# Batch 0's projections, split and logits placed as events among the norm's tiles

## The edit

The opening becomes events of stage -2. Batch b's norm, transposes, copy, row store and logits are put at steps around 2b; the projections and rope of batch 0, the gate's scaling, and the sum and cut of batch 0 (on VectorE in place of GpSimd) stand among them, and the second root, the ranks and the routing follow. The transposed rows are stored behind the loads of the first stacks. The fills of the second pair of stacks move to the "clear" event, which waits for all normed rows. Some small operations of VectorE change from tensor_scalar to tensor_tensor or scalar_tensor_tensor with broadcast constants. Logits and ranks get other PSUM banks, the wait for the routing moves from batch 0's row-maximum products to its first transposed scores, and five products whose results nobody reads stand ahead of the first transposes.

```diff
@@ -59,7 +59,7 @@
 XBUF, FBUF, HBUF, WBUF = 7, 3, LAG, LAG + 1
-CUT_BY_DVE = (2,)
+CUT_BY_DVE = (0, 2)
@@ -82,6 +82,31 @@
+    for b in range(B):
+        put(-2, 2 * b, "norm", b)
+        put(-2, 2 * b, "T", b)
+        put(-2, 2 * b + 1, "xnT", b)
+        put(-2, 2 * b + 1, "xnout", b)
+        put(-2, 2 * b + 3, "logits", b)
+        put(-2, 24, "xnTout", b)
+    for c in range(2):
+        put(-2, 3 + 2 * c, "Q", (0, c))
+        put(-2, 10 + 2 * c, "rope", (0, c))
+    put(-2, 1, "gate", 0)
+    for name, k in (("sum", 13), ("hi", 14), ("rest", 15), ("mid", 15), ("low", 17), ("parts", 18)):
+        put(-2, k, name, 0)
+    for half in range(2):
+        put(-2, 19, "stack", (0, half))
+    put(-2, 16, "ms", 0)
+    put(-2, 19, "rr", 0)
+    put(-2, 20, "rank", 0)
+    put(-2, 20, "route", 0)
+    put(-2, 22, "rowt", 0)
+    put(-2, 22, "clear", 0)
+    put(-2, 22, "e2", 0)
+    put(0, 2, "pvzero", 0)
+    put(-2, 39, "wload", 0)
@@ -89,14 +114,16 @@
             put(i, q0 - 3, "xq", b)
-        for c in range(2):
-            put(i, q0 + 2 * c, "Q", (b, c))
-        apart = (4, 7, 8, 11, 12) if i >= 0 else (4, 5, 7, 8, 10)
-        for name, k in zip(("sum", "hi", "rest", "mid", "low"), apart):
-            put(i, q0 + k, name, b)
-        put(i, 24 if b == 1 else q0 + 11 if b == 0 else q0 + 15, "parts", b)
-        put(i, 25 if b == 1 else q0 + 12 if b == 0 else q0 + 17, "stack", (b, 0))
-        put(i, 39 if b > 1 else 26 if b == 1 else q0 + 13, "stack", (b, 1))
+        if b > 0:
+            for c in range(2):
+                put(i, q0 + 2 * c, "Q", (b, c))
+                put(i, q0 + 2 * c, "rope", (b, c))
+            apart = (4, 7, 8, 11, 12) if i >= 0 else (4, 5, 7, 8, 10)
+            for name, k in zip(("sum", "hi", "rest", "mid", "low"), apart):
+                put(i, q0 + k, name, b)
+            put(i, 24 if b == 1 else q0 + 15, "parts", b)
+            put(i, 25 if b == 1 else q0 + 17, "stack", (b, 0))
+            put(i, 39 if b > 1 else 26, "stack", (b, 1))
@@ -118,13 +145,6 @@
-    put(-2, 5, "logits", 0)
-    put(-2, 6, "rank", 0)
-    put(-2, 6, "route", 0)
-    put(-2, 39, "wload", 0)
-    put(-2, 12, "rowt", 0)
-    put(-2, 12, "clear", 0)
-    put(-2, 14, "e2", 0)
@@ -176,6 +196,7 @@
 YBUF = 3
+WARM_UP = 5
@@ -253,6 +274,7 @@
         scale, gate = sb("scale", [P, 1]), sb("gate", [P, E])
+        eps, three_halves = sb("eps", [P, 1]), sb("three_halves", [P, 1])
@@ -264,7 +286,7 @@
         ST_BANK, S_BANK, PV_BANK, RING_BANK = (0, 1), (2, 3), 4, (5, 6, 7)
-        LOGIT_BANK, RANK_BANK = S_BANK
+        T_BANKS, LOGIT_BANK, RANK_BANK = (0, 2, 3), PV_BANK, 1
@@ -382,16 +404,15 @@
-            for b in range(B):
-                sp.wait_ge(rows_ready, NQ * (b + 1))
-                sp.dma_start(xn_rows[b], xall[:, NQ * b:NQ * (b + 1), :]).then_inc(xn_out, 16)
-            for b in range(B):
-                sp.wait_ge(xnT_copied, b + 1)
-                sp.dma_start(xnT_d[:, b * S:(b + 1) * S], xnT[:, b * S:(b + 1) * S]).then_inc(xnT_out, 16)
...
                 for name, a in events:
-                    if name == "xv":
+                    if name == "xnout":
+                        sp.wait_ge(rows_ready, NQ * (a + 1))
+                        sp.dma_start(xn_rows[a], xall[:, NQ * a:NQ * (a + 1), :]).then_inc(xn_out, 16)
+                    elif name == "xnTout":
+                        sp.wait_ge(xnT_copied, a + 1)
+                        sp.dma_start(xnT_d[:, a * S:(a + 1) * S], xnT[:, a * S:(a + 1) * S]).then_inc(xnT_out, 16)
+                    elif name == "xv":
@@ -512,11 +533,12 @@
             made(nc.gpsimd.memset(onef, 1.0))
+            made(nc.gpsimd.memset(eps[:, :], EPS))
+            made(nc.gpsimd.memset(three_halves[:, :], 1.5))
...
-            for par in range(2):
-                nc.gpsimd.memset(ks[par][:, :, :].bitcast(F32), BF16_ONES).then_inc(stacks_made[par], 1)
-                nc.gpsimd.memset(qs[par][:, :, :].bitcast(F32), 0.0).then_inc(stacks_made[par], 1)
+            nc.gpsimd.memset(ks[0][:, :, :].bitcast(F32), BF16_ONES).then_inc(stacks_made[0], 1)
+            nc.gpsimd.memset(qs[0][:, :, :].bitcast(F32), 0.0).then_inc(stacks_made[0], 1)
@@ -534,6 +556,9 @@
+                        pool.wait_ge(rows_ready, NT)
+                        nc.gpsimd.memset(ks[1][:, :, :].bitcast(F32), BF16_ONES).then_inc(stacks_made[1], 1)
+                        nc.gpsimd.memset(qs[1][:, :, :].bitcast(F32), 0.0).then_inc(stacks_made[1], 1)
@@ -579,12 +604,6 @@
             nc.scalar.activation(sq[:, :], va[:, :], ACT.Sqrt).then_inc(sq_done, 1)
-            for b in range(B):
-                act.wait_ge(xnT_ready, b + 1)
-                nc.scalar.copy(xnT[:, b * S:(b + 1) * S], bank[:, b % 4, :]).then_inc(xnT_copied, 1)
-                if b == 3:
-                    act.wait_ge(r_dve, R_MS)
-                    nc.scalar.activation(sq[:, :], va[:, :], ACT.Sqrt).then_inc(sq_done, 1)
@@ -611,7 +630,13 @@
                 for name, a in events:
-                    if name == "oc":
+                    if name == "xnT":
+                        act.wait_ge(xnT_ready, a + 1)
+                        nc.scalar.copy(xnT[:, a * S:(a + 1) * S], bank[:, T_BANKS[a % 3], :]).then_inc(xnT_copied, 1)
+                    elif name == "ms":
+                        act.wait_ge(r_dve, R_MS)
+                        nc.scalar.activation(sq[:, :], va[:, :], ACT.Sqrt).then_inc(sq_done, 1)
+                    elif name == "oc":
@@ -704,7 +729,8 @@
             link(ins)
-            link(v.tensor_scalar(va[:, :], mv[:, :, 1], EPS, None, ALU.add))
+            dve.wait_ge(consts_made, CONSTS)
+            link(v.tensor_tensor(va[:, :], mv[:, :, 1], eps[:, :].to_broadcast([P, NT]), ALU.add))
@@ -713,25 +739,9 @@
                 link(v.tensor_tensor(rt[:, :], rt[:, :], va[:, :], ALU.mult))
-                link(v.tensor_scalar(rt[:, :], rt[:, :], -0.5, 1.5, ALU.mult, ALU.add))
+                link(v.scalar_tensor_tensor(rt[:, :], rt[:, :], -0.5, three_halves[:, :].to_broadcast([P, NT]), ALU.mult, ALU.add))
...
-            link(v.tensor_tensor(rt[:, :], rs[:, :], rs[:, :], ALU.mult))
-            link(v.tensor_tensor(rt[:, :], rt[:, :], mv[:, :, 1], ALU.mult))
-            link(v.tensor_scalar(va[:, :], rt[:, :], EPS, None, ALU.add))
-            assert n_r[0] == R_MS
-            for t in range(NT):
-                v.tensor_scalar(xall[:, t, :], xall[:, t, :], mv[:, t, 0:1], rs[:, t:t + 1],
-                                ALU.subtract, ALU.mult).then_inc(rows_ready, 1)
...
-            v.memset(bank[:, PV_BANK, :], 0.0).then_inc(pv_zeroed, 1)
...
-            dve.wait_ge(small_in, 16 * SMALL_LOADS)
-            link(v.tensor_scalar(gate[:, :], gate[:, :], scale[:, 0:1], None, ALU.mult))
-            assert n_r[0] == R_GATE
-            rsqrt(rr[:, :], 2)
-            assert n_r[0] == R_RR
@@ -754,8 +764,7 @@
             def route():
-                dve.wait_ge(logits_ready, 1)
-                dve.wait_ge(consts_made, CONSTS)
+                dve.wait_ge(logits_ready, B)
@@ -823,6 +832,25 @@
                         v.tensor_tensor(nm[:, :, 2, :], mrest[:, :, :], nm[:, :, 1, :], ALU.subtract).then_inc(split_done, 1)
+                    elif name == "norm":
+                        for t in range(NQ * a, NQ * (a + 1)):
+                            v.tensor_scalar(xall[:, t, :], xall[:, t, :], mv[:, t, 0:1], rs[:, t:t + 1],
+                                            ALU.subtract, ALU.mult).then_inc(rows_ready, 1)
+                    elif name == "gate":
+                        dve.wait_ge(small_in, 16 * SMALL_LOADS)
+                        link(v.tensor_tensor(gate[:, :], gate[:, :], scale[:, :].to_broadcast([P, E]), ALU.mult))
+                        assert n_r[0] == R_GATE
+                    elif name == "ms":
...
+                        link(v.tensor_tensor(rt[:, :], rs[:, :], rs[:, :], ALU.mult))
+                        link(v.tensor_tensor(rt[:, :], rt[:, :], mv[:, :, 1], ALU.mult))
+                        link(v.tensor_tensor(va[:, :], rt[:, :], eps[:, :].to_broadcast([P, NT]), ALU.add))
+                        assert n_r[0] == R_MS
+                    elif name == "rr":
+                        rsqrt(rr[:, :], 2)
+                        assert n_r[0] == R_RR
+                    elif name == "pvzero":
+                        v.memset(bank[:, PV_BANK, :], 0.0).then_inc(pv_zeroed, 1)
@@ -848,13 +876,13 @@
                         v.tensor_tensor(b2_parts[:, 2, :], b2_raw[:, :], b2_parts[:, 1, :], ALU.subtract).then_inc(weights_made, 1)
-                    elif name == "Q":
+                    elif name == "rope":
...
                             atleast(dve, low_done, b)
-                        src = ring_bank((name, a))
+                        src = ring_bank(("Q", a))
@@ -934,13 +962,10 @@
             pe.wait_ge(ident_made, 2)
-            for b in range(B):
-                pe.wait_ge(rows_ready, NQ * (b + 1))
-                if b >= 4:
```

(28 more changed lines are left out.)

## The program it belongs to

```python
xn = _layernorm(x, axis=-1)                       # (x - m) / sqrt(v + eps)
# attention
KQV = jnp.einsum('bsd,ed->bse', xn, W_KQV)
K, Q, V = jnp.split(KQV, [D, 2 * D], axis=-1)     # then to 16 heads
Q, K = _rope(Q, freqs), _rope(K, freqs)
scores = jnp.einsum('bhqd,bhkd->bhqk', Q, K) / sqrt(d)
probs = softmax(where(causal, -inf, scores))
s = einsum('bsd,ed->bse', heads(probs @ V), W_O)
# mixture of experts on the same normed rows
ms = jnp.mean(xn * xn, axis=-1, keepdims=True)
t = xn * jax.lax.rsqrt(ms + EPS) * norm_scale
logits = t @ gate_w + gate_b
top_v, top_i = jax.lax.top_k(logits, 2)           # weights: softmax(top_v)
h = _swiglu(t @ w1 + b1);  y = h @ w2 + b2        # per expert, weighted sum
out = x + s * _silu(xn + y)
```

## The kernel as it stood

| | before |
|---|---|
| median of 3 runs | 575.28 us (574.9 to 576.27) |
| the profiled execution's own time | 578.22 us |
| its span | 576.4 us |
| busy: PE, PE weight loads, DVE, ACT, POOL | 80%, 51%, 85%, 61%, 68% |
| chain that ended last, by engine | DVE 46%, PE 21%, POOL 14%, issue 9%, DMA 6% |
| its largest lines | row maxima (DVE) 16%, indirect writes of sorted rows (POOL) 11% |

### One profiled run, no edit

How to read it: one execution, slowest core, us unless ns; L and a number is a source line. 1 busy time by engine, 2 the same in 40 slices (tenths; PEclk the granted TensorE clock), 3 DMA queues, 4 the chain that set the end, 5 groups by cost and what they waited for, 6 DMA issues and landing times.

```text
span 576.4 us, 11759 instructions
## 1 busy us (share of the span) xinstructions
PE 459.6 (80%) x3606; PEld 294.0 (51%) x3658; DVE 488.9 (85%) x1775; ACT 353.3 (61%) x679; POOL 393.6 (68%) x511
## 2 busy tenths in 40 slices
PE   0380575786799899989999899989999886877875
PEld 0270111433376576666676667656676654434432
DVE  6948698699679989999899989998999986898672
ACT  0236010455576777787877777688877854556871
POOL 9341777777356977598667866698578857777750
PEclk9985655799899999999999999999999999999996
DMA  8966937515431264215621354116421365465661
GB/s 253 360 209 112 210 129 162 149 46 136 122 76 49 58 142 94 65 31 121 123 66 48 85 114 104 51 28 149 111 60 30 92 104 139 121 157 135 179 175 48
DMA packets 71945, 66.89 MB, mean 116 GB/s; under 512 B 9627, under 2 KB 63643, under 8 KB 69787
## 3 DMA queue, kind: packets, MB, share of 16 engines
q1 hardware_dynamic: 67787, 57.74, 40.2%
q0 software_dynamic: 4096, 8.40, 5.5%
HBM read 37.65 MB, written 28.45 MB: 115 GB/s over the span
## 4 chain that ended last, share of the span: by engine, by line
DVE 46%; PE 21%; POOL 14%; issue 9%; DMA 6%; ACT 2%; SPq 1%; DVEq 0%; POOLq 0%
DVE bank L803 16%; POOL sorted_d L558 11%; DVE lin L871 6%; PE bank L1030 6%; DVE glu L867 4%; DMA xall<-xn_d 4%; DVE lin L881 3%; DVE rowmax L803 3%; PE bank L1102 3%; PE bank L992 2%; PE bank L1080 2%; PE bank L1004 2%; PE bank L1090 1%; DVE xall L725 1%; PE bank L963 1%
## 5 line engine op out<-in xcount | busy, mean ns | idle before, releaser
L803 DVE CUSTOM_DVE_ANT_0 bank<-bank,mask 128x512 f32<-128x512 f32 (+3 forms) x512 | 239.8, 512 | 41.2 <-PE bank L992 40.1
L608 ACT ACTIVATE probs<-bank 128x512 f32<-128x512 f32 x320 | 187.6, 603 | 87.7 <-PE bank L973 65.0
L992 PE MATMUL bank<-ks,qs 96*128 96x512 bf16 (+3 forms) x512 | 133.2, 324 | 50.5 <-DVE rowmax L803 29.7
L546 POOL TENSOR_SCALAR lin<-lin,xall 128x128 f32<-128x128 f32 x144 | 90.8, 640 | 76.0 <-DVE lin L871 76.0
L963 PE MATMUL bank<-qs,ks 128*128 128x384 bf16 (+3 forms) x460 | 103.3, 295 | 3.8 <-ACT probs L608 2.2
L992 PEld LDWEIGHTS bank<-ks,qs 96*128 96x128 bf16 x512 | 44.2, 101 | 102.5 <-DVE rowmax L803 66.7
L1030 PE MATMUL bank<-probs,vs 128*16 128x512 f32 (+3 forms) x1024 | 85.2, 453 | 2.3 <-ACT probs L608 0.7
L558 POOL DMA_INDIRECT sorted_d<-xall,index x64 | 64.0, 1001 | 32.7 <-issue 19.1
L803 DVE DVE_READ_ACCUMULATOR2_ANT rowmax<- 128x1 f32 x512 | 71.2, 139 | 0.0
L669 ACT COPY xall<-weights 128x840 f32 x72 | 64.2, 892 | 4.4 <-issue 3.8
L963 PEld LDWEIGHTS bank<-qs,ks 128*128 128x128 bf16 x512 | 47.4, 99 | 34.9 <-issue 4.1
(11 more groups left out here) (157 smaller groups left out, 708.7 us busy)
## 6 DMA issues: line engine op xcount, KB each, us to landing
parts_d<-parts SPq DMA_DIRECT2D x16, 384.0 KB, 4.5
ks<-parts_d SPq DMA_DIRECT2D x96, 64.0 KB
sorted_d<-probs SPq DMA_DIRECT2D x4, 1152.0 KB, 8.5
xs<-sorted_d SPq DMA_DIRECT2D x72, 64.0 KB, 2.5
y_d<-slot SPq DMA_DIRECT2D x72, 64.0 KB, 1.5
xall<-in_x SPq DMA_DIRECT2D x16, 256.0 KB, 4.7
xp<-xnT_d SPq DMA_DIRECT2D x14, 256.0 KB, 2.9
qs<-parts_d SPq DMA_DIRECT2D x16, 192.0 KB
```

The costliest lines, as they stand in the source:

```text
L546: nc.gpsimd.tensor_scalar(lin[:, a % HBUF, at], lin[:, a % HBUF, at], chosen[:, a % WBUF, LIN_B + c:LIN_B + c + 1], None, ALU.add).then_in ...
L608: nc.scalar.activation(dst, src, ACT.Exp, scale=float(DH) ** -0.5).then_inc(exp_done, 1)
L803: ins = v.tensor_tensor_reduce(out=scores, in0=scores, in1=mask[:, S - w:S], scale=1.0, scalar=LEAST, op0=ALU.add, op1=ALU.max, accum_out= ...
L992: ins = nc.tensor.matmul(out[:, col:col + w], qs[par][0:MROW, h, P * qt:P * (qt + 1)], ks[par][0:MROW, h, 0:w], start=True, stop=True, ski ...
```

## Measured

Change in run time: -1.4%.

| | before | after |
|---|---|---|
| median | 575.09 us (4 runs, 574.88 to 576.27) | 568.0 us (4 runs, 566.87 to 569.97) |
| ratio | 1 | 0.9856, 95% interval 0.9817 to 0.9895 |
| the profiled execution's own time, span | 578.22, 576.4 us | 569.97, 567.8 us |
| norm begins | 22.14 us | 15.94 us |
| routing begins (first product on the logits) | 42.03 us | 36.30 us |

The time fell by 7.1 us, 568.0 us against the 567.5 forecast. The ratio is the one on record; the quotient of the two medians is 0.9877. First the timeline of the opening after the change, as in the earlier trace rows: start, us, engine, line, operation.

The account below looks back on a forecast made before the run. The opening's chain up to the 64 indirect writes, with the score path nearly as late, was taken as the bound. Writes 7 to 8 us earlier, passed on nearly whole, gave 567.5 us, between 563.0 and 572.5.

Parts of the forecast that it names:

- The end follows the writes, and the later stages keep their length: Stages 1 to 7: unchanged, so the writes' shift of 7 to 8 us should reach the end nearly whole.
- The norm starts 6.0 us earlier: VectorE's 128x32 add ahead of the norm, 6.18 us: with two fills moved and another add form, 6.0 us go.
- The routing's second operation no longer waits for that subtraction, worth 1.2 us: Routing: its second operation waited for GpSimd's subtraction; losing that wait saves about 1.2 us before the writes.
- TensorE's sum of 16.2 us from 16.6 to 33: Opening on TensorE: 8 x 0.66 us transposes, 1.72 projections and 9.15 logits, 16.2 in all, from about 16.6 to 33.
- the forecast 35 to 36: Start of routing: near 35 to 36 us instead of 42.0, after TensorE's sum, the split's last parts and the second root.
- The logits run beside the norm and no longer stand alone on the chain: Opening: logits that stood alone for 9.15 us behind the transposes run beside the norm's 8.29 us.
- The score path follows: Score path beside the writes: split ends near 34 us instead of 43.9, first stacks land 8 to 9 us earlier.
- The way to a slower kernel that the prediction named: Stacks' transfers: held up by row stores and weights, the score path starts no earlier; 578 us, chance of slower 0.06.

## Review

### Why the prediction was right in its time, and which steps missed

The kernel fell from 575.09 to 568.0 us, 7.1 us, against a forecast of 567.5. The main cause is that two of GpSimd's fills no longer stand ahead of the norm: the norm starts 6.20 us earlier, and the chain of the opening (norm, transposes, logits, routing, then 64 indirect writes on GpSimd) begins its writes 6.95 us earlier (52.14 us for 59.09). With these fills moved and nothing else, the old kernel took 570.45 us for 576.22, and its writes came 5.65 us earlier. The 6.95 us are 6.20 from the norm's start, less 0.47 by which the stretch from there to the routing grew, and 1.22 between the routing's start and the first write (17.06 us before, 15.84 after).

*The end follows the writes, and the later stages keep their length: right.* From the landing of the first sorted block to the end it is 420.98 us before and 420.91 after. An agreement to 0.07 us is partly luck: from the landing of the last indirect write to the end, the traces of these two kernels and of four variants of them show 421.0 to 424.0 us.

*The norm starts 6.0 us earlier: right.* It starts 6.20 us earlier. GpSimd's fills held VectorE's tensor_scalar operations until 19.8 us. With only the fills of the second pair moved behind the norm, the old add took 0.18 us and the norm began at 16.48 us for 22.14 (ratio of the times 0.9897); with only the form of the add changed, the wait of 6.18 us turned into one of 4.59 at the next tensor_scalar, and the kernel took 575.32 us (ratio 0.9979), not told from before. It is the fills' move that counts: even with every small operation in its new form, fills left in front held the norm's own first tiles for 4.88 us in place of 1.11. The Trainium skill, "SBUF — State Buffer", section "Who interferes with whom", has it that a tensor_scalar of VectorE in a two-port mode and a GpSimd instruction block each other for the whole instruction, while a tensor_tensor with two inputs in SBUF contends only with a GpSimd instruction that reads SBUF. The traces agree: beside fills, which only write, tensor_scalar took 6.18, 4.59 and 4.88 us and tensor_tensor 0.19; beside GpSimd's subtraction, which reads, a tensor_tensor of the routing took 1.66 us in place of 0.42.

*The routing's second operation no longer waits for that subtraction, worth 1.2 us: right.* It went from 1.66 to 0.42 us, and the 1.22 us above are this.

*TensorE's sum of 16.2 us from 16.6 to 33: the length came out, the start missed.* From its first transposes to its last logits TensorE took 16.1 us, but from 19.36 to 35.43. The five idle products (their results are read by nobody), which the sum left out, hold it until 19.5 us, 2.5 us after the norm's first batch. The 16.6 was early too: without the products the first transposes began at 17.07. That the length came out has two sides. Most transposes and logits ran at 2.4 GHz, but near 28.3 us, in the middle of the logits, the granted clock fell to 1.2 GHz, and the eight logit passes of one batch went from 0.96 to 1.72 us. The windows of TensorE after the change (window, its length, busy us, granted clock as a share of full, DMA share, GB/s) show the fall:

```profile
26.00:28.00 2.00, 2.00 (x21) 1.00 1.03 291
28.00:29.00 1.00, 1.00 (x8) 0.65 1.00 285
29.00:30.00 1.00, 1.00 (x7) 0.50 0.99 283
```

The routing began at 36.30 us all the same, just past the forecast 35 to 36, and that is partly luck: two errors cancelled. TensorE was 2.4 us later with its last logits than forecast, but these were not on the chain, which left TensorE at the last transposes (32.23 us) and ran through ScalarE's copy and the split of batch 0 (done at 35.11) and the second root on VectorE.

*The logits run beside the norm and no longer stand alone on the chain: missed as a gain.* The prediction had the norm 6.0 us earlier and the routing 6 to 7, so by its own numbers up to 1 us was to come from the overlap. The stretch from the norm's start to the routing's was 19.89 us before and 20.36 after: the overlap gave nothing there. With the fills alone moved it was 20.41 us, although the logits stood alone for 9.81 us as before. The whole change begins its writes 1.30 us earlier than that kernel, of which the norm's start is 0.54, this stretch 0.05 and the rest of the routing 0.71; the intervals of the two times overlap (0.9817 to 0.9895, and 0.983 to 0.9964), so what all the rest of the change adds to the fills' move is not told from nothing in time.

The other way about, the whole change with the fills left in front began its writes 6.18 us earlier than the old kernel in its trace, though the norm's first tiles were held. The transposes then started 1.2 us later than with the whole change (20.54 for 19.36), and the last sixteen logit passes took 1.90 us in place of 3.42 at 1.2 GHz: the late start was partly won back. By the traces the two parts would replace each other almost wholly (5.65 and 6.18 us, 6.95 together, not 11.8). The medians are less clear: 5.8 us for the fills alone, 3.4 for the rest alone (572.81 us, ratio 0.9935, from runs between 569.35 and 580.6), 7.1 for both, measured apart. How far the two add up stays open.

*What the prediction did not price: the idle products pay.* The whole change without them took 573.96 us (ratio 0.9956, 0.9915 to 0.9998, all of it above the whole change's 0.9817 to 0.9895) and began its writes at 57.58 us, 5.44 later. The transposes then started 2.3 us earlier, but TensorE took about twice as long for each operation all through the opening: from the first transposes to the last logits 23.8 us (17.07 to 40.9), where it was 16.1 with the products and 19.1 with only the fills moved in the old order (17.74 to 36.85). This holds for the traced execution and, by their times, for most of the ten: six took 573.65 to 576.84 us, and four, at a lower mean granted clock in the records, 569.33 to 572.79. In the traced one the record stays at 1.00 until past 62 us, which lifts its mean clock; in the four TensorE may have come up to speed without the products, but no trace shows it.

*The score path follows: right in direction, its size near.* The split of batch 0 ended at 35.11 us, against a forecast near 34 and 43.9 before, and the first row-maximum scores came 9.76 us earlier, against 8 to 9 for the first stacks. The way to a slower kernel that the prediction named, stores and weights that hold up the stacks, did not happen: TensorE's first wait for the stacks went from 11.2 to 8.4 us.

### What to carry to other kernels

Changes aimed at one chain should be run apart, each alone: here the move of two fills took 5.8 us of time by itself, and the large rearrangement around it added no more than the noise could hide. An instruction that lasts thirty times as long as its neighbours of the same shape (6.18 us against 0.2) and ends with another engine's instruction was a wait here, and it moved to the next operation that could be held while what held it stayed. When small products are moved onto the critical path, look at how long each takes there: the same eight logit passes took 0.96 us or 1.72. And set a trace beside the times of all the runs: one kernel here had its writes 6.18 us earlier in its trace and only 3.4 us less in its median.

### What the runs showed of the hardware

TensorE's speed and the granted clock in the records did not always agree. In the trace of the changed kernel without its idle products the records show full clock (same columns as above), but the operations took twice their time:

```profile
20.00:24.00 4.00, 4.00 (x14) 1.00 0.99 408
24.00:28.00 4.00, 4.00 (x15) 1.00 0.98 278
28.00:32.00 4.00, 4.00 (x21) 1.00 0.74 217
```

Eight logit passes took 1.72 us there, as they did after the whole change at a granted 0.50, and TensorE was busy throughout. Likewise, with the idle products, the time of one of their passes went from 0.85 us to 0.44 at 18.06 us, while the record stood at 1.00 from the start:

```profile
17.21 0.34 PEld L968 LDWEIGHTS bank<-probs,ident 128*128 128x128 f32 x1 [0.52 <-issue]
18.06 0.20 PEld L968 LDWEIGHTS bank<-probs,ident 128*128 128x128 f32 x1 [0.52 <-issue]
18.50 0.19 PEld L968 LDWEIGHTS bank<-probs,ident 128*128 128x128 f32 x1 [0.24 <-issue]
18.93 0.14 PEld L1027 LDWEIGHTS bank<-ident,xall 128*128 128x128 f32 x1 [0.24 <-DVE xall L837]
```

The loads come 0.85, 0.44 and 0.43 us apart. In all six traces the record stands at 1.00 from the start of the span, ahead of any product; whether that is a granted clock or only the lack of an entry, no run shows. The Trainium skill, "TensorE: Matmul & The Clock Gate", section "What's actually happening", says that the array's default state is throttled and that activity releases it; the trace with the products agrees, while in the trace without them TensorE worked from 17.07 to 40.9 us and stayed slow. Its section "Seeing it yourself" warns that the clock's trace events can be unreliable on this chip, which these rows bear out: durations of like operations were the safer sign here. Why the transposes, logits and projections did not bring TensorE up to speed in that trace, while in the old order the transposes did (the weight loads of four went from 0.72 us to 0.42 at 27.4 us), was not settled, and by the times of that kernel's ten runs it need not be so in each of them.
